# Products of ones by ones, read by nobody, in TensorE's gaps at both ends of a decoder layer

### What does this kernel compute?

```python
z, xBC, dt = split(x @ W_in.T)             # 512 | 512 + 16 + 16 | 8
xBC = silu(causal_conv4(xBC)); dt = softplus(dt + dt_bias)
y = ssd(xs * dt, A * dt, B, C) + xs * D    # selective scan, 8 heads of 64
y = rmsnorm(y * silu(z)) * norm_w @ W_out.T
...
sim = q @ k.T; attn = softmax(sim); out = (attn @ v) @ Wout
...
h = gelu(h @ w1 + b1); h = gelu(h @ w2 + b2); h = gelu(h @ w3 + b3)
c = sigmoid(h @ w4 + b4)                   # per token, in each of three cycles
g = sigmoid(global_net(mean(x)))           # per sequence
```

### Which lines change?

A function `warm(n)` issues n products of `ones` (128 x 128) by `ones`, in float32, into bank 0. Calls of it are put into TensorE's list: 127 products among the work of sequences 0 and 1, and 45 among the last work of sequences 62 and 63. No call stands in the loop over the sequences. The semaphore `set_split`, which VectorE raises after it has filled `ones` and other constants, is now made ahead of TensorE's block, and `warm` waits for it. Nothing else differs.

```diff
--- before.py
+++ after.py
@@ -184,6 +184,7 @@
         ring_turn = (4, 5)
         set_dve, set_act, set_pool = sems("set_dve", "set_act", "set_pool")
 
+        (set_split,) = sems("set_split")
         set_hi, set_w = sems("set_hi", "set_w")
 
         p_bcdt, p_x, p_z, p_cb, p_xcT, p_y, p_out, p_ms = sems(
@@ -269,6 +270,12 @@
                                 [w_in_lo[:, k, c0:c0 + n] for k in range(KT)],
                                 [x_hi[:, k, :] for k in range(KT)], [x_lo[:, k, :] for k in range(KT)])
 
+
+            def warm(n):
+
+                pe.wait_ge(set_split, 1)
+                for _ in range(n):
+                    mm(banks[0][:, 0:P], ones[:, 0:P], ones[:, 0:P], start=True, stop=True)
 
             def bcdt(s):
                 if not live(s):
@@ -580,10 +587,15 @@
 
             pe.wait_ge(set_pool, SET_POOL)
             pe.wait_ge(set_dve, 1)
+            warm(7)
             bcdt(0)
+            warm(5)
             in_x(0, 0)
+            warm(30)
             in_x(0, 1)
+            warm(39)
             turn_dc(0)
+            warm(10)
             xcT(0, 0)
             cb(0)
             xcT(0, 1)
@@ -591,16 +603,23 @@
             in_z(0, 1)
             y_pair(0, 0)
             y_pair(0, 1)
+            warm(4)
             y_pair(0, 2)
+            warm(2)
             y_pair(0, 3)
+            warm(4)
             bcdt(1)
             in_x(1, 0)
+            warm(4)
             out_proj(0)
             mean_square(0)
+            warm(7)
             ctxT(0)
+            warm(6)
             turn_dc(1)
             in_x(1, 1)
             x1T(0)
+            warm(9)
             k_tile(0, 0)
             q_pair(0, 0)
             k_tile(0, 1)
@@ -857,26 +876,37 @@
             turn(last, 14)
             layer(last - 1, 1, 3)
             turn(last, 15)
+            warm(2)
             values(last, 1)
             layer(last - 1, 2, 1)
             w_o(last, 0)
             w_o(last, 1)
             layer(last - 1, 2, 2)
+            warm(1)
             layer(last - 1, 2, 3)
             x2_turn(last)
+            warm(8)
             layer(last, 0, 0)
+            warm(3)
             layer(last, 0, 1)
             glob(last, 0)
+            warm(1)
             glob(last, 1)
             layer(last, 0, 2)
             glob(last, 2)
             layer(last, 0, 3)
             twisted(last)
+            warm(12)
             layer(last, 1, 1)
+            warm(2)
             layer(last, 1, 2)
+            warm(1)
             layer(last, 1, 3)
+            warm(13)
             layer(last, 2, 1)
+            warm(1)
             layer(last, 2, 2)
+            warm(1)
             layer(last, 2, 3)
 
 
@@ -1887,7 +1917,6 @@
                 normed(s, "ffn", [out_sb[:, i, :]], [out_sb[:, i, :]], P, d_ffn[i], l_ffn[i], first=i)
 
 
-            (set_split,) = sems("set_split")
             a0, a1 = cols["conv_w"][0], cols["conv_b"][1]
             def weights(s, n):
```

### What does the profiler show before the change?

The page is one execution under the profiler, slowest core; times in us unless marked ns, Lnnn a source line. Parts: engine busy times, 40 slices in busy tenths (PEclk is TensorE's granted clock), DMA queues, the critical chain, the costliest instruction groups (busy, mean ns, idle before and its releaser), DMA issues.

```text
span 3687.5 us, 79359 instructions
## 1 busy us (share of the span) xinstructions
PE 3615.9 (98%) x26880; PEld 3100.3 (84%) x26880; DVE 3158.2 (86%) x7458; ACT 3081.8 (84%) x7558; POOL 1801.5 (49%) x3084
## 2 busy tenths in 40 slices
PE   5999999999999999999999999999999999999997
PEld 4888888888888888888888888888888888888885
DVE  6888888888988888888888889888888888888874
ACT  5788888888888888888888888888888888888874
POOL 3355454454554554554554545545545545545442
PEclk9999999999999999999999999999999999999997
DMA  3212212212112112112122121121121121221210
GB/s 100 59 45 59 61 40 67 60 41 67 52 50 67 51 50 64 52 52 64 37 67 61 40 67 56 45 67 51 50 64 54 50 64 45 59 61 40 67 31 24
DMA packets 312355, 203.27 MB, mean 55 GB/s; under 512 B 55056, under 2 KB 310928, under 8 KB 311952
## 3 DMA queue, kind: packets, MB, share of 16 engines
q1 hardware_dynamic: 311952, 198.20, 18.5%
HBM read 180.17 MB, written 17.96 MB: 54 GB/s over the span
## 4 chain that ended last, share of the span: by engine, by line
PE 96%; ACT 1%; DVE 1%; POOL 1%; issue 0%; POOLq 0%; DVEq 0%; ACTq 0%
PE psum L264 36%; PE psum L466 10%; PE psum L482 9%; PE psum L454 9%; PE psum L361 6%; PE psum L493 6%; PE psum L529 5%; PE psum L349 5%; PE psum L535 2%; PE psum L544 2%; PE psum L333 1%; PE psum L394 1%; PE psum L506 1%; PE psum L323 1%; PE psum L372 1%; PE psum L556 1%
## 5 line engine op out<-in xcount | busy, mean ns | idle before, releaser
L1030 ACT ACTIVATE prob<-psum,nmax 128x376 f32<-128x376 f32 x1024 | 587.2, 580 | 7.7 <-DVE nmax L1743 6.1
L2480 POOL TENSOR_TENSOR Lm<-Lm,G 128x384 f32<-128x384 f32 x512 | 497.8, 1013 | 87.0 <-DVE out_sb L1871 69.2
L466 PE MATMUL psum<-ident,prob 128*128 128x128 f32 (+1 forms) x3072 | 483.0, 276 | 3.5 <-DVE probT L1766 1.2
L1743 DVE TENSOR_REDUCE nmax<-psum 128x2 f32<-128x752 f32 x512 | 473.8, 926 | 7.0 <-PE psum L454 6.7
L466 PEld LDWEIGHTS psum<-ident,prob 128*128 128x128 f32 (+1 forms) x3072 | 355.2, 141 | 66.0 <-issue 46.3
L1508 DVE SCALAR_TENSOR_TENSOR u<-psum,par,u 128x255 f32<-128x255 f32 (+5 forms) x960 | 401.7, 467 | 1.7 <-ACT u L904 0.9
L1040 ACT ACTIVATE probT<-psum 128x384 f32<-128x384 f32 x512 | 253.4, 495 | 168.2 <-PE psum L466 160.8
L264 PE MATMUL psum<-x_hi,w_in_hi 128*128 128x256 f32 (+1 forms) x1152 | 344.7, 299 | 17.2 <-DVE w_in_lo L1899 7.9
L482 PE MATMUL psum<-probT,V 128*64 128x256 f32 (+1 forms) x3072 | 360.5, 383 | 1.0 <-ACT probT L1040 0.7
L264 PE MATMUL psum<-x_hi,w_in_lo 128*128 128x256 f32 (+1 forms) x1152 | 325.4, 282 | 0.0
L264 PE MATMUL psum<-x_lo,w_in_hi 128*128 128x256 f32 (+1 forms) x1152 | 324.6, 282 | 0.0
(11 more groups left out here) (225 smaller groups left out, 11857.1 us busy)
## 6 DMA issues: line engine op xcount, KB each, us to landing
Lm<-cum_row SPq DMA_DIRECT2D x64, 1024.0 KB, 5.1
Lm<-cum_row SPq DMA_DIRECT2D x64, 512.0 KB, 6.5
invT<-inv_row SPq DMA_DIRECT2D x256, 128.0 KB, 3.0
xT_sb<-in_xT SPq DMA_DIRECT2D x64, 256.0 KB, 2.7
x_sb<-in_x SPq DMA_DIRECT2D x64, 256.0 KB, 2.9
result<-out_sb SPq DMA_DIRECT2D x64, 256.0 KB, 2.3
inv_row<-inv_t SPq DMA_DIRECT2D x512, 1.0 KB
ctx_sb<-in_ctx SPq DMA_DIRECT2D x64, 120.0 KB, 2.1
```

The costliest lines, as they stand in the source:

```text
L466: t = tr(banks[b][0:m, j * P:(j + 1) * P], prob[:, r, j0:j0 + m], ident[:, :])
L1030: act(prob[:, r, :], b[:, 0:NK], ACT.Exp, bias=nmax[:, n:n + 1], accum_out=psum_row[:, n:n + 1]).then_inc(a_exp, 1)
L1743: e.tensor_reduce(nmax[:, 2 * n:2 * n + 2], psum[:, b:b + 2, 0:NK], AX.X, ALU.max, negate=True).then_inc(d_max, 1)
L2480: t = tt(Lm[:, h, :], Lm[:, h, :], G[:, :], ALU.mult)
```

### How long did it take before?

| | before |
|---|---|
| median of 3 runs | 3687.12 us (3685.8 to 3687.18) |
| profiled execution: its own time, its span | 3689.46 us, 3687.5 us |
| mean granted TensorE clock | 0.994 |
| TensorE busy (PE) | 3615.9 us, 98% of the span |
| VectorE, ScalarE, GpSimd busy | 86%, 84%, 49% |
| TensorE in the chain that ended last | 96% |

### What was predicted before the run?

TensorE was taken to bound the loop throughout, with gains only at the two ends, where its clock falls: 3687.1 - 6.5 (end) - 3 (start) = 3677.6 us, range 3673 to 3683 us.

### What happened to the run time?

Change in run time: -0.25%.

The changed kernel takes 3678.84 us (median of 12 runs, 3678.21 to 3679.86). The kernel before took 3687.84 us in the same comparison (12 runs, 3685.51 to 3690.02). The ratio is 0.9975, with a 95% interval of 0.9968 to 0.9983, so the change takes off 9.0 us. The profiled execution took 3678.82 us, with a span of 3676.8 us and a mean granted clock of 0.999 (0.994 before).

A forecast was written before the change was run, and what follows sets the result against it.

The forecast's parts named there:

- The low clock is on the path at the end: Last stretches, one or two sequences: a serial chain through all engines; clock 0.50 makes four second-layer products 2.06 us, not 1.07.
- The size of it: Last x2 transposes to the end: full clock would save about 8.5 us; 6.5 us expected, as the clock may fall once.
- about 17 us of PE work: Chain from the last x2 transposes to the end: its TensorE work before the change, nearly all at half clock.
- The start, 3 us around 60 to 73 us: About 10 us at half clock there: 3 us gained, part met by VectorE's and GpSimd's chains; the loop shifts it whole.
- Before 40 us VectorE and the loads set the pace: Program start, before 40 us: a faster TensorE gives little there; no gain counted.
- The price of an added product: Gaps at both ends: a 128-column product takes 0.11 us, 0.22 us at half clock; 39 cost 4.3 to 8.6 us.
- they end before what TensorE waits for arrives: Gaps at both ends: 39 products fit in 10.20 us, 13 in some 3.4 us; nothing on the path moves back.
- The way to the other side: Both ends: too few products, clock stays half, they delay real ones at 0.22 us each; 3692 us; chance of slower 0.02.

### Why was the prediction right?

The prediction was 3677.6 us, in a range of 3673 to 3683 us, most likely faster; the kernel took 3678.84 us against 3687.84 us before. The main cause of the gain: at the end of the program TensorE's clock stays at its full level. With the added products at the end alone, and none at the start, the kernel took 3679.99 us against 3688.55 us, 8.6 us less. In the same comparison the kernel with products at both ends (without the first 91, which turned out to give nothing) took 3678.72 us, 9.8 us less, and the one with the start alone 3687.32 us, 1.2 us less.

- **"The low clock is on the path at the end, because the work there is one serial chain."** Right. From the last sequence's second pair of x2 transposes to the end of the span the kernel before needed 41.9 us, the changed one 33.8 us. Four second-layer products on that chain went from 2.06 to 1.12 us, four fourth-layer ones from 1.24 to 0.73 us. Between 3650 and 3680 us the granted clock before was 0.50, the level of 1.2 GHz, but for the stretch from 3660 to 3670 us, where it was 0.67; with the change it was 1.00, that of 2.4 GHz, until TensorE's last product. The Trainium skill, "TensorE: Matmul & The Clock Gate", section "What's actually happening", puts it as "the default state is throttled, and activity releases the throttle"; the traces agree, 0.50 before and 1.00 after between 3650 and 3660 us.
- **The size of it, 6.5 us of a ceiling of 8.5, since the clock might fall once.** Too small. It did not fall before the last product in the changed kernel's trace, and the end gave 8.2 us there and 8.6 us by the medians of the kernel with the end alone. The ceiling came from "about 17 us of PE work" on that chain, read too low: the pieces of TensorE on it add up to 19.6 us before, and to 9.0 us after. The time gained, 8.2 us, is less than this difference, since in the first cycle the path after runs over VectorE's work instead.
- **It is the clock, and not that the queue is kept full.** With products of 2 columns in place of 128 in the same gaps PE was recorded busy for 9.13 and 8.98 of 10 us, the clock was 0.83 and 0.50 all the same, and the kernel took 3689.98 us, no faster than before.
- **The start, 3 us around 60 to 73 us, handed through the loop whole.** The mechanism is right and the term too large. In the pair of traces the changed kernel is 2.3 us ahead at 72.54 us, and 2.1 to 2.2 us ahead at 1042.6 and 3452.0 us, so the loop does hand it on. With the products at the start alone the medians lay only 1.2 us apart (ratio 0.9998, 0.9989 to 1.0007, which does not exclude zero), and the last sequence's transposes came 2.1 us earlier on the mean of three traces against three. The errors of the two ends have opposite signs and nearly cancel: about 8.6 and 1.2 us stand where 6.5 and 3 stood. That the total came within 1.2 us is luck to that extent.
- **"Before 40 us VectorE and the loads set the pace."** Right, and GpSimd after them. Without the first 91 products of the start the kernel took 3678.72 us, the same. The projections ended 1.3 us earlier in the changed kernel, and GpSimd's six products of the decay matrix, from 42.03 us before and 42.04 us after, took it all back.
- **The price of an added product, 0.11 us at full clock and 0.22 us at half.** This step failed. It was read off transposes, which are one instruction each; a float32 product is two (so an x4 in the chain is four instructions, and the "four products" of the prediction and of this text are two), and 26 products took 5.97 us, 0.23 us each. At half clock the first 7 took 3.32 us, 0.47 each. The longest calls still fit: 39 products took 9.83 us and left 1.16 us idle (the gap, 10.20 us before, was 11.0 us here), and 13 took 3.07 us and left 0.50 us idle. The conclusion, that they end before what TensorE waits for arrives, was meant to hold at either clock, and at half clock it would not have: by 0.47 us each, 39 would need some 18 us and 13 some 6 us (an estimate from the first 7). The error did no harm because the clock was full at the end and for most of the call of 39, and that was luck. With every call at the end doubled it no longer holds even at the full clock, and the kernel took 3683.75 us, 4.9 us more than the changed one.
- **The way to the other side, the clock not held and the products in the way.** It can happen, but not with these counts. With the counts at the end halved (19 products for 45) the kernel took 3681.01 us, with runs from 3677.82 to 3683.22 us: the clock fell in the traced one and cost part of the gain. With the products of 2 columns, at half clock, one call of 13 took 5.54 us and pushed back the layer behind it.

### What carries over to other kernels?

Where a tuned kernel ends in a serial chain through all engines, look at the granted clock there stretch by stretch, and compare the length of one product on that chain with the same product in the loop; a mean clock of 0.994 hid 8 us. Filling TensorE's gaps with products that nobody reads gave that back here, as long as each call ends within its gap: take the price of one from the same type and form (a float32 product is two instructions), fill most of the gap and not all, and use products of 128 columns, as those of 2 columns did not help here. Where another engine or the loads set the time, as up to 48 us here, the filling does nothing, and 91 of the 172 products of this change could be left out.

### What did the runs show of the hardware?

- **The added products of 2 columns took as much time as those of 128, and the clock fell all the same.** With weights of 128 columns, 24 instructions of 2 columns took 2.74 us and 24 of 128 columns took 2.84 us. Busy time in the profile is thus no measure of what holds the clock: with the products of 2 columns TensorE was busy for 8.98 of 10 us at a granted clock of 0.50, and between 3650 and 3660 us it was busy for 8.30 us at 0.50 before the change and for 8.48 us at 1.00 after it. The Trainium skill, "TensorE: Matmul & The Clock Gate", section "LDWEIGHTS (loading the stationary operand)", gives P / 1.2 ns for a load of P columns, so 107 ns for 128, as an estimate; the pace of 2.74 us / 24 = 114 ns is near it, as if the loads set the pace, which no run here tested by itself; each load alone is recorded at 192 ns (median in the changed kernel), longer than the page's figure. At half clock the pace differs from it too: 26 took 5.54 us, 213 ns each, so the pace follows the clock.
- **The fall of the clock comes at different moments, which is the likeliest source of the spread of the kernel before.** It came in different cycles in the two traces with nothing added at the end, of the kernel before and of the one with products at the start alone. 31 runs of the kernel before lay between 3682.47 and 3691.23 us, nearly 9 us apart, with nothing changed; the mean granted clock was 0.996 in the fastest and 0.989 in the slowest of them, though the runs between do not follow it strictly. Of 12 runs each in one comparison, the kernel before lay within 4.5 us and the changed one within 1.7 us; with twice the products at the end, which left TensorE busy for 9.72 and 9.99 of 10 us from 3650 to 3670 us, 11 runs lay within 0.8 us. So products in the gaps bought steadiness as well as time; that the clock is the reason is likely and not shown.
- **The clock fell in a stretch that is almost all work.** In the changed kernel it was 0.83 in the stretch from 20 to 30 us, with TensorE busy for 9.64 of 10 us. By the product lengths it fell at 21.0 us, in split products that came behind 60 added instructions in a row (6.86 us) and 1.97 us of idle time, which lay just ahead of the stretch. Why it fell there stays open.
- **The granted clock of the first 40 us is not to be trusted alone.** The rows say 1.00 there for the kernel before, but the product lengths say half, as these two lines of PE's timeline show, first of before and then of after:

```profile
20.46 0.41 PE L264 MATMUL psum<-x_hi,w_in_lo 128*128 128x256 f32 x1
```

```profile
20.55 0.28 PE L265 MATMUL psum<-x_hi,w_in_lo 128*128 128x256 f32 x1
```

At 62 us in the kernel before, where the rows have the fall (0.63), such a product goes from 0.28 to 0.41 us.
